# Eight gates kept in DRAM by batch 0 and fetched by the seven later batches

### What is the reference?

```python
def L0(x, W, U, w_scale):                 # W = adj, (8, 2048, 2048); U (2048, 16)
    Ws = 0.5 * (W + swapaxes(W, -1, -2))
    A = sigmoid(U @ U.T)
    K = Ws * A[None, :, :]
    d = rsqrt(maximum(K.sum(axis=-1), 1e-12))
    K = K * d[:, :, None] * d[:, None, :]
    return w_scale * einsum('bnm,bmc->bnc', K, x)

def L1(input, adj, weight, bias):
    support = einsum('bnf,fo->bno', input, weight)
    return einsum('bmn,bmo->bno', adj, support) + bias

x = layernorm(x + L0(x, adj, U, w_scale))
x = layernorm(x + L1(x, adj, weight, bias))
```

### What was edited?

In batch 0 the sigmoid of eight chunks (the first of each of the last eight groups) is also computed into a slot in SBUF, one of four, and written from there to DRAM. In batches 1 to 7 those chunks have no gate product and no sigmoid: ScalarE's own DMA queue fetches the gate into a slot, issued six chunks earlier, and ScalarE copies it into the PSUM bank where the gate would have stood, once VectorE has read that bank. The multiply is unchanged. The slots are buffers that the mix uses for transposed blocks. Seven of the eight gates are 128x512 elements of four bytes (256 KB), one is 128x256.

```diff
--- before.py
+++ after.py
@@ -43,6 +43,8 @@
 FIRST = 4
 CLEAR_AT = 1
 KT = 6
+KEPT = (16, 19, 22, 25, 28, 31, 34, 37)
+KEPT_AHEAD = 6
 Z_ORDER = (2, 0, 3, 1)
 
 
@@ -173,6 +175,9 @@
 
         again = reloads[row]
         return 16 * ((1 + again) * (b if row >= EARLY else t) + (1 if n == 1 else 1 + again))
+
+    SLOTS = KT - 2
+    gates_kept = nc.dram_tensor("gates_kept", [len(KEPT), P, CW], F32, kind="Internal").ap()
 
     with ExitStack() as ctx:
         def sb(name, shape, dt=F32):
@@ -251,6 +256,9 @@
         sum_done = sem("sum_done")
         acc_step = sem("acc_step")
         sums_zero = sem("sums_zero")
+        gate_kept = sem("gate_kept")
+        gate_saved = [sem(f"gate_saved{k}") for k in range(SLOTS)]
+        gate_in = [sem(f"gate_in{k}") for k in range(SLOTS)]
         k_done = sem("k_done")
         col_ready = sem("col_ready")
         col_out = sem("col_out")
@@ -305,6 +313,10 @@
         def bank(b, c):
             return since(b, c) % 3 if since(b, c) >= 0 else 3
 
+        def formed(b, c):
+
+            return NCH * b - len(KEPT) * max(b - 1, 0) + c + 1 - (sum(k <= c for k in KEPT) if b else 0)
+
         def by_tile(ps):
 
             return ps[:, :, :].rearrange("p b n -> p (b n)").bitcast(BF16).rearrange("q (t p) -> q p t", t=T)
@@ -439,6 +451,8 @@
 
             def gate_chunk(b, c):
 
+                if b and c in KEPT:
+                    return
                 j, g, blocks = chunks[c]
                 w = P * len(blocks)
                 if since(b, c) >= 3:
@@ -674,9 +688,45 @@
 
         @block.scalar
         def _(act):
+            def of_slot(k):
+                return sum(1 for n in range(len(KEPT)) if n % SLOTS == k)
+
+            def kept_slot(n):
+                return kt_more[:, n % SLOTS, 0:P * len(chunks[KEPT[n]][2])]
+
+            def save_gate(n):
+                act.wait_ge(gate_kept, n + 1)
+                act.dma_start(gates_kept[n][:, 0:P * len(chunks[KEPT[n]][2])], kept_slot(n)).then_inc(gate_saved[n % SLOTS], 16)
+
+            def fetch_gate(b, n):
+                if b == 1 and n == 0:
+                    for k in range(SLOTS):
+                        act.wait_ge(gate_saved[k], 16 * of_slot(k))
+                if n < SLOTS:
+                    act.wait_ge(kt_used, NF * b)
+                else:
+                    act.wait_ge(gate_done, NCH * b + KEPT[n - SLOTS] + 1)
+                act.dma_start(kept_slot(n), gates_kept[n][:, 0:P * len(chunks[KEPT[n]][2])]).then_inc(gate_in[n % SLOTS], 16)
+
             def gate(b, c):
-                act.wait_ge(gate_ready, NCH * b + together(b, c) + 1)
-                act.activation(banked(gate_banks, b, c), banked(gate_banks, b, c), ACT.Sigmoid).then_inc(gate_done, 1)
+                if c in KEPT:
+                    n = KEPT.index(c)
+                    if b == 0:
+                        if n >= SLOTS:
+                            act.wait_ge(gate_saved[n % SLOTS], 16 * (n // SLOTS))
+                        act.wait_ge(gate_ready, c + 1)
+                        act.activation(kept_slot(n), banked(gate_banks, b, c), ACT.Sigmoid).then_inc(gate_kept, 1)
+                    else:
+                        act.wait_ge(k_done, NCH * b + c - 2)
+                        act.wait_ge(gate_in[n % SLOTS], 16 * (of_slot(n % SLOTS) * (b - 1) + n // SLOTS + 1))
+                        act.copy(banked(gate_banks, b, c), kept_slot(n)).then_inc(gate_done, 1)
+                if b == 0 or c not in KEPT:
+                    act.wait_ge(gate_ready, formed(b, together(b, c)))
+                    act.activation(banked(gate_banks, b, c), banked(gate_banks, b, c), ACT.Sigmoid).then_inc(gate_done, 1)
+                if b == 0 and c in KEPT:
+                    save_gate(KEPT.index(c))
+                if b and c + KEPT_AHEAD in KEPT:
+                    fetch_gate(b, KEPT.index(c + KEPT_AHEAD))
 
             def degrees(b):
                 act.wait_ge(col_ready, b + 1)
```

### Where does the old version spend its time?

How to read it: one execution, slowest core, us unless ns; L and a number is a source line. 1 busy time by engine, 2 the same in 40 slices (tenths; PEclk the granted TensorE clock), 3 DMA queues, 4 the chain that set the end, 5 groups by cost and what they waited for, 6 DMA issues and landing times.

```text
span 866.4 us, 13545 instructions
## 1 busy us (share of the span) xinstructions
PE 828.6 (96%) x4864; PEld 421.4 (49%) x4864; DVE 573.2 (66%) x1557; ACT 314.6 (36%) x663; POOL 259.4 (30%) x166
## 2 busy tenths in 40 slices
PE   4779999999999999999999999999999999999996
PEld 3445445554455544555345544555445554455533
DVE  4981479655796368962788547965589636896146
ACT  4454323432343414444235332343234341444300
POOL 1660037300581006800176003730058100680000
PEclk9999999999999999999999999999999999999999
DMA  8990998659967598577976589865987759850761
GB/s 335 421 345 1 328 356 292 236 168 367 340 220 290 176 373 302 171 291 250 390 269 204 224 313 367 289 220 179 363 336 240 291 184 371 297 170 1 264 246 25
DMA packets 79842, 227.57 MB, mean 263 GB/s; under 512 B 38688, under 2 KB 38816, under 8 KB 63392
## 3 DMA queue, kind: packets, MB, share of 16 engines
q1 hardware_dynamic: 79328, 226.65, 71.7%
q10 hardware_dynamic: 448, 0.07, 0.0%
HBM read 222.50 MB, written 4.19 MB: 262 GB/s over the span
## 4 chain that ended last, share of the span: by engine, by line
PE 80%; DMA 10%; DVE 6%; issue 2%; SPq 1%; POOL 1%; ACT 0%; POOLq 0%; DVEq 0%
PE ps_a L512 21%; PE ps_o L565 21%; DMA rows<-in_adj 10%; PE ps_t L494 9%; PE ps_t L436 7%; PE ps_c L494 4%; PE ps_c L436 4%; PE ps_a L454 3%; PE ps_o L636 2%; PE ps_v L454 2%; PE ps_o L576 2%; DVE rows L791 1%; PE ps_c L463 1%; PE ps_v L551 1%; PE ps_o L436 1%
## 5 line engine op out<-in xcount | busy, mean ns | idle before, releaser
L411 POOL TENSOR_TENSOR shared<-shared,rows 128x1024 f32<-128x1024 f32 (+7 forms) x160 | 258.7, 1617 | 517.4 <-ACT shared L725 444.7
L565 PE MATMUL ps_o<-rows,xs 128*64 128x512 f32 x896 | 213.9, 603 | 1.3 <-DVE xs L858 0.9
L679 ACT ACTIVATE ps_a<-ps_a 128x512 f32<-128x512 f32 (+3 forms) x195 | 93.8, 519 | 255.1 <-PE ps_a L454 255.1
L512 PE MATMUL ps_a<-rows,shared 128*64 128x512 f32 x640 | 176.4, 600 | 0.0
L783 DVE TENSOR_TENSOR rows<-rows,ps_t 128x512 f32<-128x512 f32 (+3 forms) x195 | 111.8, 608 | 25.8 <-PE ps_t L436 25.8
L791 DVE SCALAR_TENSOR_TENSOR rows<-rows,ps_a 128x512 f32<-128x512 f32 (+3 forms) x195 | 112.0, 606 | 1.8 <-ACT ps_a L679 0.5
L436 PEld LDWEIGHTS ps_t<-ident,rows 128*128 128x128 f32 x669 | 73.4, 143 | 80.9 <-issue 55.7
L565 PEld LDWEIGHTS ps_o<-rows,xs 128*64 128x64 f32 x896 | 56.2, 136 | 110.3 <-issue 110.3
L436 PE MATMUL ps_t<-ident,rows 128*128 128x128 f32 x669 | 98.8, 286 | 7.2 <-DMA rows<-in_adj 2.8
L512 PEld LDWEIGHTS ps_a<-rows,shared 128*64 128x64 f32 x640 | 50.1, 136 | 92.0 <-issue 85.3
L703 ACT COPY shared<-ps_t 128x512 f32<-128x512 f32 x64 | 34.5, 595 | 146.8 <-PE ps_t L494 146.8
(11 more groups left out here) (118 smaller groups left out, 799.1 us busy)
## 6 DMA issues: line engine op xcount, KB each, us to landing
rows<-in_adj SPq DMA_DIRECT2D x128, 1024.0 KB, 6.9
rows<-in_adj SPq DMA_DIRECT2D x128, 512.0 KB, 8.1
rows<-in_adj SPq DMA_DIRECT2D x64, 256.0 KB, 9.0
xs<-in_x SPq DMA_DIRECT2D x8, 512.0 KB, 6.9
out<-xs SPq DMA_DIRECT2D x7, 512.0 KB, 3.8
out<-xs SPq DMA_DIRECT2D x2, 128.0 KB, 2.1
out<-xs SPq DMA_DIRECT2D x4, 64.0 KB, 1.7
rows<-in_L_gnn_U SPq DMA_DIRECT2D x1, 128.0 KB, 2.1
```

The source lines that it names most:

```text
L411: pool.tensor_tensor(acc, acc, rows[:, place(j, par), lo * P:hi * P], ALU.add).then_inc(acc_step, 1)
L512: product = pe.matmul(ps_a[C * half:C * half + C, phase, :], z[:, i], moving, start=first, stop=True, skip_group_check=True)
L565: last = pe.matmul(ps_o[C * q:C * q + C, h, :], xs[:, par, m, :], rows[:, place(m, par), g * CW:(g + 1) * CW], start=(m == spread_order[0] ...
L679: act.activation(banked(gate_banks, b, c), banked(gate_banks, b, c), ACT.Sigmoid).then_inc(gate_done, 1)
```

### How fast was the old version?

| What | Value |
|---|---|
| median time | 871.54 us |
| profiled execution: time, span | 868.17 us, 866.4 us |
| busy: TensorE, VectorE, ScalarE, GpSimd | 828.6, 573.2, 314.6, 259.4 us |
| data moved, all queues | 227.57 MB |
| stretch 221 to 267 us (build of batch 2): TensorE, VectorE, ScalarE, GpSimd busy | 44.83, 39.01, 19.40, 32.35 us |
| DMA share 224 to 238, 238 to 253, 253 to 271 us | 0.85, 0.70, 0.57 |
| granted clock of TensorE, whole span | 0.998 of full speed |

### Did it help?

Slower: a run takes 2.6% more time than it did.

The change made the kernel slower: 893.37 us median (890.08 to 896.21) against 871.8 us (four runs each; 871.54 was the median of the first three). The ratio worked out from the single runs is 1.0257 (95% interval 1.0221 to 1.0294), that of the two medians 1.0247. The profiled execution took 894.3 us, its span is 892.2 us.

A forecast was written before the change was run, and what follows sets the result against it. The prediction took TensorE, busy 96% of the span, as the bound. From 871.5 us it subtracted 6.3 us for removed gate products and added 1 us for fetches and batch 0: 866.2 us, 8 times in 10 between 859 and 875.

The forecast's parts named there:

- The failed step: Added DMA traffic, batches 0 to 7: short row waits, most fetches at DMA share 0.7 or less; about 1 us taken back.
- The way to the other side that was named: Building the next batch: 256 KB fetches land after 9.0 us, delaying copies and multiplies; 1.5 us lost a batch; slower 0.18.
- Batch 0, priced at next to nothing: Batch 0: 2 MB of writes while it loads and eight extra sigmoids, within about 1 us taken back together with the fetches.
- A gate product: TensorE, second half of each window: each removed product worth 0.25 us, all 56 at most about 13 us.
- the copies cost as much as the sigmoids: ScalarE, building batches 1 to 7: a copy replaces each sigmoid at about the same length, 0.59 against 0.58 us.
- VectorE sets the pace in the late groups: Late build groups: VectorE's waits for transposes vanish, so TensorE's gain can only eat about 1.2 us of waits.
- 6.3 was forecast: Seven batch builds: 0.9 us won in each from removed gate products, 6.3 us in all.

### Why was the prediction wrong?

The forecast was 866.2 us, between 859 and 875, faster at 0.72. The kernel took 893.37 us.

- **Main cause: the fetches of kept gates take DMA time from loads of adj rows that TensorE needs just in time.** The window of a batch, in which its second layer is multiplied, also builds the next batch. A row of that batch can only be loaded once TensorE's spread pieces have freed its place, about two groups before its first chunk is transposed. In the window of batch 5 row 11 was in 4.8 us after its issue before the change, 0.4 us ahead of TensorE; with the fetches it took 8.3 us, and TensorE stood 3.05 us. Over all whole rows the median load went from 6.9 to 8.0 us, and TensorE's waits for rows rose from 6.8 us (4.0 and 2.8 at the transposes into its two PSUM buffers) to 25.5 us (22.2 and 3.3). Without the fetches the changed kernel took 870.05 us, no different from before; the same transfers added to the kernel before, read by nobody, brought it to 886.4 us; the first four fetches of each batch alone cost the whole loss (891.09 us), the last four nothing (869.84 us); with an eighth of the bytes the kernel took 872.36 us. The transfers alone made 16 us of a loss that is 23 us between the changed kernel and the one without fetches; why they cost less where the gate products stay was not isolated.
- **The failed step.** The prediction called TensorE's waits for rows short, 4.0 us at the dearest place, said that most fetches fall where the DMA share is 0.7 or less, and took back about 1 us for them and batch 0. That term came to some 23 us for the fetches (893.37 against 870.05 us without them), and batch 0 cost about 4.5 us besides. A short wait was read as room. It meant the opposite: before the change rows 9 to 12 landed 0.3 to 0.8 us ahead of TensorE in the window of batch 5, and in that of batch 1 row 10 already came 1.11 us late. TensorE's waits for rows grew by 18.7 us over the 28 fetches that come first, four in each of seven windows: 0.67 us for each, close to the 0.62 us of all DMA engines that 256 KB take at 421 GB/s (an estimate). And the fetches that count are issued two groups before their copies, from 236 us on in the window of batch 1, among the row loads, not in the emptier half. On the clock of the profile before, that is 229 us, and the DMA share there was 0.85 (224 to 238 us).
- Two queues did not help. The Trainium skill, in "DMA: Bandwidth & Descriptors", section "Issuing engines are not separate DMA queues", says that transfers started by the scalar, sync or gpsimd engine run on the same 16 DMA engines and interleave; the trace agrees, with rows on SyncE's queue landing 1.1 us later for the fetches on ScalarE's.
- **The way to the other side that was named** had the right side, and neither the mechanism nor the size. It said that fetches land too late, so that ScalarE holds its copies. They landed in 5.6 us, the copies waited 3.3 us in all, and VectorE's waits for ScalarE stayed as they were. (Its own price, 1.5 us in each of seven batches, comes to 882 us and not to the 878 that it gave; and the fetches move 13.8 MB, not 14.4. Neither bears on the outcome.)
- **Batch 0, priced at next to nothing, cost about 4.5 us** in the profiled execution: the last save, among the loads of batch 1's first rows, took 8.58 us to land, ScalarE waited 3.7 us for it before the first turn of the mix, TensorE 3.1 us for ScalarE, and the first product came at 70.97 instead of 66.49 us. The rest is TensorE's clock: after that wait it was granted 0.57 of full speed in 66 to 70 us. With only the last four fetches left the same wait took 3.0 us, the clock stayed at 1.00, and the first product came at 69.55 us. With the fetches alone added to the kernel before, so that nothing is saved, it came at 66.29 us.
- **What held.** A gate product was worth 0.22 us of TensorE (forecast 0.25), the copies cost as much as the sigmoids (0.59 us), and VectorE sets the pace in the late groups. From the first product of the first mix to that of the last, the kernel before took 718.3 us, the changed kernel without fetches 714.9 us and the one with the last four fetches only 712.8 us: 3.4 and 5.5 us won, where 6.3 was forecast. These are single executions and that gain is not isolated further; with the saves of batch 0 against it, both runs came out even with the kernel before.
- **TensorE's clock took a part.** Windows of batch 5 after (length, then busy time and instructions of TensorE, its weight loads, VectorE, ScalarE and GpSimd; granted clock, DMA share, GB/s):

```profile
645.00:665.00 20.00, 19.71 (x111) 9.19 (x108) 15.94 (x49) 7.67 (x14) 10.54 (x8) 1.00 0.97 359
...
671.50:677.50 6.00, 5.91 (x17) 2.28 (x18) 2.38 (x7) 1.60 (x3) 3.08 (x2) 0.52 0.59 170
677.50:683.00 5.50, 5.50 (x36) 2.89 (x34) 5.13 (x13) 2.32 (x5) 2.47 (x2) 1.00 0.69 258
```

  After a wait of 3.05 us for row 11 in that window, the clock stood at 0.52, nearly its lower level of 1.2 GHz, for 6 us, and two pieces took 3.68 us instead of 1.94. The same followed waits of 3.18 us in the window of batch 3 (0.57 in 462 to 466 us) and of 2.24 us in that of batch 6 (0.57 in 776 to 780 us). From the transposes that had waited to those of the next group took 6.46, 5.40 and 5.24 us there, against 3.77 us at full clock in batch 1: 5.8 us in three windows, and about 1 us in batch 0 (the four steps from 66.64 us on took 4.26 us, and 3.16 us where the clock stayed at 1.00). So some 7 us of the loss is the clock: an estimate, and a follower of the waits, not a cause beside them. The mean over the span does not show this. It was 0.987 of full speed, 0.998 before, but 0.988 also without the fetches, where nothing was lost: there the clock was low above all in 10 to 30 us (0.71 and 0.77), while the first rows were still being loaded.

### What carries over to other kernels?

A wait for a transfer that already shows in the trace, however short, is a sign that this transfer, and its neighbours, have little slack: look up when each landed and when it was used. Price what you add beside such loads at its full DMA time at least, and look at the moment of issue, not at that of use. Here a product recomputed on the busiest engine for 0.22 us was cheaper than a fetch that held up a just-in-time load by some 0.6 us. If something must be fetched, put it where no such load is under way; the late fetches here cost nothing that could be measured (869.84 us with them, 870.05 us without).

### What was not expected of the hardware?

How sharply place decides: some 7 MB of fetches cost 2.35% early in the build, and some 6 MB nothing measurable later in it. And how far a stall reaches: in batch 5 the 3.05 us of waiting were followed by 6 us at a granted clock of 0.52, and in batch 6 two pieces took 3.47 us after 2.24 us of waiting, while after the 2.14 us in batch 1 they still took 1.94 us.
